# On the odd cores the normalised x is turned by transposing DMAs from tile 10 on, in place of TensorE and VectorE

## The edit

On an odd core the tiles 10 to 31 of x are no longer turned by TensorE (`transposes`) and copied by VectorE. SyncE issues one transposing DMA for each of them, from `xn` into `xT` in SBUF, in the same queue as the loads of x: the turn of tile u is issued when tile u is normalised, ahead of the load that waits for the same tile. Whoever reads `xT` or overwrites `xn` waits on the DMA's semaphore, one of two by the tile's parity. Tiles 0 to 9 and the even cores stay as they were. The diff's core:

```diff
@@ -49,6 +49,8 @@
                        else [(0, 4), (4, 4), (8, 4), (12, 4), (16, 2)])
         self.nb = len(self.blocks)
         self.nx4 = 24 if odd else 12
+        self.tdma = 10 if odd else NX
+        self.turned = min(self.tdma, self.nk)
         self.ffn = [6, 8] if odd else [6, 6, 6]
         self.foff = [sum(self.ffn[:b]) for b in range(len(self.ffn))]
@@ -396,6 +398,14 @@
     return c.xs[u % 2], S[f"xin{u % 2}"], 16 * (K.nx4 // 4 + (u - K.nx4) // 2 + 1)
 
 
+def x_turned(E, K, S, u):
+
+    if u < K.tdma:
+        E.wait_ge(S["tfree"], u + 1)
+    else:
+        E.wait_ge(S[f"xt{u % 2}"], 16 * ((u - K.tdma) // 2 + 1))
+
+
 def alloc(nc, c, plans):
     def sb(name, off, cols, dt):
         return nc.alloc_sbuf_tensor_at(name, [128, cols], dt, offset=off)
@@ -583,7 +593,9 @@
                 E.wait_ge(S["vd"], 5 * (m - 2) + 3)
         if r == 0:
             E.wait_ge(S["wv2"], 16)
-            E.wait_ge(S["tfree"], NX)
+            E.wait_ge(S["tfree"], K.turned)
+            x_turned(E, K, S, NX - 2)
+            x_turned(E, K, S, NX - 1)
         elif r == 6:
             E.wait_ge(S["vt"], 2)
             E.wait_ge(S["vx"], 4 * m + 1)
@@ -639,7 +651,7 @@
         if n >= 6:
             E.wait_ge(S["vfree"], n - 5)
         if u >= 0:
-            E.wait_ge(S["tfree"], u + 1)
+            x_turned(E, K, S, u)
         else:
             E.wait_ge(S["xsd"], 1)
         b = (2 + n % 6) * 512
@@ -676,9 +688,9 @@
     for u, q in K.pro[1]:
         vjob(u, q)
     for u in range(NPRO, NX):
-        if u + 1 < K.nk:
+        if u + 1 < K.turned:
             transposes(u + 1)
-        elif u + 1 < NX:
+        elif u + 1 < NX and not odd:
             foreign(u + 1)
         for uu, q in K.it[u]:
             vjob(uu, q)
@@ -1002,11 +1017,11 @@
     xstats(0)
     xstats(1)
     for u in range(NX):
-        if u < K.nk:
+        if u < K.turned:
             E.wait_ge(S["tfull"], u + 1)
             E.tensor_copy(xT[:, :, u * 128:(u + 1) * 128],
                           c.psb[:, 0:2048].rearrange("p (i t) -> p i t", i=16)).then_inc(S["tfree"], 1)
-        else:
+        elif not odd:
             E.wait_ge(S["nrm"], u + 1)
         if u + 2 < NX:
             xstats(u + 2)
@@ -1540,8 +1558,10 @@
     def lnorm(u):
         m = u % NMV
         E.wait_ge(S["rst"], u + 1)
-        if u >= 2:
+        if u >= 2 and (not odd or u - 2 < K.tdma):
             E.wait_ge(S["tfull"], u - 1)
+        elif u >= 2:
+            x_turned(E, K, S, u - 2)
         E.activation(c.xn[u % 2][:], x_tile(c, K, S, u)[0][:], AF.Identity, scale=c.rs[:, m:m + 1],
                      bias=c.nm[:, m:m + 1]).then_inc(S["nrm"], 1)
@@ -1929,16 +1949,32 @@
 def sp_program(E, K, c, S):
     odd = K.odd
     d = c.dram
+    xT = c.xT[odd][:].rearrange("p (i t) -> p i t", i=16)
     x, vscr, ascr, yscr, out = (d[n].ap() for n in ("x", "vscr", "ascr", "yscr", "out"))
 
+
+    nt = K.tdma
+
+    def x_turn(upto):
+        nonlocal nt
+        while nt < upto:
+            E.wait_ge(S["nrm"], nt + 1)
+            if nt == K.tdma:
+                E.wait_ge(S["tfree"], K.tdma)
+            E.dma_start_transpose(xT[:, :, nt * 128:(nt + 1) * 128], c.xn[nt % 2][:]).then_inc(S[f"xt{nt % 2}"], 16)
+            nt += 1
 
     for u in range(NX):
         if 4 <= u < K.nx4 + 2:
+            x_turn(min(u - 3, NX))
             E.wait_ge(S["nrm"], u - 3)
         elif u >= K.nx4 + 2:
+            x_turn(min(u - 1, NX))
             E.wait_ge(S["nrm"], u - 1)
         to, sem, v = x_tile(c, K, S, u)
         E.dma_start(to[:], x[u * 128:(u + 1) * 128, :]).then_inc(sem, 16)
+    if odd:
+        x_turn(NX)
 
 
     def v_load(h):
```

More of the change, by code:

```diff
@@ L731, in scores @@
                 E.wait_ge(S["vd"], 5 * NVP)
-            E.wait_ge(S["tfree"], K.nk)
+            E.wait_ge(S["tfree"], K.turned)
+            if odd:
+                x_turned(E, K, S, NX - 2)
+                x_turned(E, K, S, NX - 1)
         if g >= 2:
@@ L1021, in v_weights @@
         E.wait_ge(S["wv3"], 16)
-        E.wait_ge(S["tfull"], NX)
+        x_turned(E, K, S, NX - 2)
+        x_turned(E, K, S, NX - 1)
         E.tensor_tensor(c.vT1[:], B12, B11, op=ALU.subtract).then_inc(S["vt"], 1)
@@ L1034, in v_sum @@
         S1, S2, S3, S4 = (t[:].rearrange("p (i t) -> p i t", i=8) for t in c.vS)
+        x_turned(E, K, S, 2 * m)
+        x_turned(E, K, S, 2 * m + 1)
         if m > 0:
```

## The program it belongs to

```python
def _layernorm(x, axis=-1, eps=1e-5):
    m = jnp.mean(x, axis=axis, keepdims=True)
    v = jnp.var(x, axis=axis, keepdims=True)
    return (x - m) / jnp.sqrt(v + eps)

def attn(x, Wq, Wk, Wv, Wo):                 # x: (4, 4096, 2048), 16 heads
    q, k, v = (x @ Wq), (x @ Wk), (x @ Wv)   # each to (B, T, 16, 128)
    scores = jnp.einsum('bthd,bshd->bhts', q, k)
    scores = scores * jnp.tril(jnp.ones((T, T)))
    a = jax.nn.softmax(scores / T ** 0.5, axis=-1)
    return jnp.einsum('bhts,bshd->bthd', a, v).reshape(B, T, 2048) @ Wo

def ffn(x, gate_w, up_w, down_w, gate_s, up_s, down_s):   # 2048 -> 5632 -> 2048
    g = jnp.einsum('th,ih->ti', x, gate_w) * gate_s
    u = jnp.einsum('th,ih->ti', x, up_w) * up_s
    return jnp.einsum('ti,hi->th', jax.nn.silu(g) * u, down_w) * down_s

x = x + _layernorm(attn(_layernorm(x)))
x = x + _layernorm(ffn(_layernorm(x)))
```

## Baseline

| | |
|---|---|
| time, median of 3 runs | 3437.89 us (3434.61 to 3934.46) |
| time of the profiled execution | 3437.57 us |
| its span, slowest core (core 7) | 3436.0 us |
| spans of the even cores | 3371.7, 3364.0, 3367.7, 3365.1 us |
| spans of the odd cores | 3434.1, 3432.9, 3431.0, 3436.0 us |
| TensorE, VectorE, ScalarE, GpSimd busy | 98%, 62%, 38%, 10% of the span |
| stage 1 on core 7: first product of `vproduct` | 291.4 us |

### Its profile

The page is one execution under the profiler, slowest core; times in us unless marked ns, Lnnn a source line. Parts: engine busy times, 40 slices in busy tenths (PEclk is TensorE's granted clock), DMA queues, the critical chain, the costliest instruction groups (busy, mean ns, idle before and its releaser), DMA issues.

```text
span 3436.0 us, 53729 instructions; the slowest of 8 cores (3364.0 to 3436.0 us)
## 1 busy us (share of the span) xinstructions
PE 3353.0 (98%) x17564; PEld 1668.3 (49%) x17564; DVE 2147.3 (62%) x2850; ACT 1305.4 (38%) x1704; POOL 349.6 (10%) x674
## 2 busy tenths in 40 slices
PE   6999999999999999999989999999999999999997
PEld 3544444555555555555534456666444444444443
DVE  4454436888888888877785776666446444343536
ACT  3441016777777777777762221111001121111001
POOL 1110001111111111111111211111000000000001
PEclk9999999999999999999999999999999999999998
DMA  8553139777877666566865569766887776545557
GB/s 236 156 158 64 44 74 112 138 139 132 140 135 141 142 134 142 130 141 110 98 161 188 194 227 277 248 224 219 237 270 230 229 223 203 153 153 148 156 151 276
DMA packets 223653, 578.26 MB, mean 168 GB/s; under 512 B 109776, under 2 KB 109776, under 8 KB 195024
## 3 DMA queue, kind: packets, MB, share of 16 engines
q1 hardware_dynamic: 130672, 402.74, 37.6%
q0 software_dynamic: 21984, 148.91, 24.2%
q10 hardware_dynamic: 70720, 23.08, 2.6%
HBM read 544.26 MB, written 210.76 MB: 220 GB/s over the span
## 4 chain that ended last, share of the span: by engine, by line
PE 93%; DVE 2%; DMA 2%; issue 1%; ACT 1%; POOL 0%; SPq 0%; DVEq 0%; ACTq 0%; POOLq 0%
PE ps L888 27%; PE ps L718 18%; PE ps L941 13%; PE ps L758 9%; PE ps L738 8%; PE ps L605 6%; PE ps L833 6%; PE ps L649 5%; DMA xs<-x 2%; DVE acc L1110 1%; PE ps L614 1%; DVE st L980 0%; PE ps L808 0%; DMA yl<-yscr 0%; ACT xn L1545 0%
## 5 line engine op out<-in xcount | busy, mean ns | idle before, releaser
L1636 ACT ACTIVATE P<-ps 128x1024 bf16<-128x1024 f32 (+2 forms) x752 | 738.3, 984 | 352.4 <-PE ps L738 274.6
L1110 DVE TENSOR_TENSOR acc<-acc,P 128x1024 f32<-128x1024 f32 (+4 forms) x752 | 743.9, 989 | 78.6 <-POOL P L1888 8.8
L718 PE MATMUL ps<-xT_o,wr_o 128*128 128x512 bf16 (+1 forms) x3072 | 748.6, 370 | 2.1
L888 PE MATMUL ps<-z,gw 128*128 128x512 bf16 x2464 | 532.0, 379 | 0.0
L718 PEld LDWEIGHTS ps<-xT_o,wr_o 128*128 128x128 bf16 x3072 | 297.5, 98 | 310.4 <-issue 9.0
L758 PE MATMUL ps<-P,vh 128*128 128x512 bf16 (+1 forms) x1760 | 433.0, 340 | 7.1 <-POOL P L1888 6.1
L738 PE MATMUL ps<-qh_o,kh 128*128 128x512 bf16 (+1 forms) x1760 | 433.1, 340 | 4.8 <-ACT P L1636 4.1
L888 PEld LDWEIGHTS ps<-z,gw 128*128 128x128 bf16 x2464 | 241.1, 98 | 290.7
L941 PE MATMUL ps<-dw,F 128*128 128x512 bf16 x1232 | 267.2, 379 | 0.0
L758 PEld LDWEIGHTS ps<-P,vh 128*128 128x128 bf16 x1760 | 170.4, 98 | 173.7 <-issue 13.6
L888 PE MATMUL ps<-z,gr 128*128 128x384 bf16 x1408 | 239.7, 326 | 4.6 <-ACT tmp L1768 2.4
(11 more groups left out here) (160 smaller groups left out, 2997.5 us busy)
## 6 DMA issues: line engine op xcount, KB each, us to landing
guc<-gu POOLq DMA_DIRECT2D x44, 1024.0 KB, 11.4
gr<-guc SPq DMA_DIRECT2D x44, 1024.0 KB, 8.4
gw<-sgu SPq DMA_DIRECT2D x88, 512.0 KB, 4.5
dw<-sdw SPq DMA_DIRECT2D x80, 512.0 KB, 4.8
sgu<-gs POOLq DMA_DIRECT2D x66, 512.0 KB, 5.8
gw<-guc SPq DMA_DIRECT2D x66, 512.0 KB, 5.1
dw<-dwc SPq DMA_DIRECT2D x60, 512.0 KB, 5.1
dwc<-dw POOLq DMA_DIRECT2D x22, 1024.0 KB, 15.2
```

The lines of the kernel that those rows point to most:

```text
L718: t = E.matmul(c.ps[:, b:b + w], c.wr[odd][n % 3][:, i * 128:(i + 1) * 128], xT[:, i, src:src + w], start=i == 0, stop=i == 15)
L888: t = E.matmul(c.ps[:, bk:bk + w].rearrange("p (t c) -> p t c", c=128), wt[:, gu * 1024 + k * 128:gu * 1024 + (k + 1) * 128], zf[:, k], st ...
L1110: E.tensor_tensor(c.acc[:, dst:dst + w], c.acc[:, dst:dst + w], P[:, src:src + w], op=ALU.add).then_inc(S["zs"], 1)
L1636: E.activation(c.P[g % 6][:, 0:nc], c.ps[:, b:b + nc], AF.Exp, scale=1.0 / 64.0).then_inc(S["edone"], 1)
```

## On the chip

Run time stayed within half a per cent, up by 0.44%.

The changed kernel takes 3454.27 us against 3436.99 us for the kernel before (medians of seven runs each). The ratio is 1.0044 with a 95% interval of 1.0032 to 1.0055; it leaves out the runs in which one die showed a lower clock and a time some per cent longer, as both kernels have them. The time lies within the range that the prediction gave, but it moved the other way: 6 to 11 us were to be won, and some 15 were lost (0.44% of 3437 us).

A forecast was written before the change was run, and what follows sets the result against it. TensorE was taken to bound the odd cores' first stage, and the odd cores the time. Savings of 19.6 + 4.4 less 13 to 18 us leave 6 to 11 us: 3430 us predicted, range 3415 to 3485 us.

The forecast's parts named there:

- 19.6 us of products: Odd cores' first stage: 22 tiles no longer turned by TensorE at 0.89 us each take 19.6 us off it.
- the middle of the stage: Odd cores' first stage: two buffers give about 13.8 us for two tiles, transfer and ScalarE need 8 to 9; pace holds.
- the last six tiles: End of odd cores' first stage: loads start late behind turns, 16 to 18.6 us per two tiles against 13.8; gives back 8 to 18.
- some 6 us to landing: Each 512 KB turn in the queue of x loads: some 6 us to landing, the load behind it 3 to 6 us later.
- VectorE's copies: Odd cores' first stage: the copies of turned tiles were not on the path; no gain counted for them.
- the old wait: TensorE's 4.4 us wait for a normalised tile in the odd cores' first stage, behind a slow x load; expected to go.
- The slower case that was named: Odd cores: turns take 15 us rather than 6, two tiles 18 us, time near 3490 us; slower by over 2%: chance 0.15.

## Afterwards

### Why the prediction was wrong

It said: TensorE saves 19.6 us of products, the middle of the stage keeps its pace, the last six tiles give back 8 to 18 us because their loads of x start late behind a turn, and 6 to 11 us are won. Measured was a loss of 0.44% (0.32 to 0.55%), some 15 us.

**The main cause of the loss: the turn of the last tile runs beside two loads of V's weights.** TensorE turns a tile in 0.89 us. The transposing DMA of tile 31 met two 1 MB loads that GpSimd started 2.1 us before and 0.4 us behind it, landed after 15.4 us, and left TensorE waiting 9.65 us on core 5 (9.7 to 11.0 on the four odd cores) with the job of that tile. When the job of tile 30 was done, the changed kernel was 3.0 us ahead of the one before (265.1 against 268.1 us, mean of the odd cores); the wait for tile 31, 10.5 us, and 2.1 us of slower products behind it turned that into a stage 9.6 us longer. With these two loads held until that turn had landed, and all 22 turns in place, it landed after 5.4 us, the stage ended 11.0 us earlier, and the kernel took 0.9991 (0.9980 to 1.0002) of the time before: the whole loss was gone. With only tiles 26 to 31 turned by DMA the stage ended at 298.4 us as with all 22, against 288.8 before, with 11.35 us of the 15.7 us of waits at the last tile (core 5). This is the step that failed first: the sum had no term for it. It gave every turn some 6 us to landing and looked at what stood ahead of a turn in its queue, never at what another queue did at that time. The Trainium skill, "DMA: Bandwidth & Descriptors", section "Issuing engines are not separate DMA queues", says that issuing from several engines brings no separate DMA engines; the trace agrees, since with two loads issued by GpSimd beside it a transfer of SyncE's took 15.4 us in place of 5.4.

**Right, but eaten: the 19.6 us of products.** They did go, and VectorE's copies were not on the path. With the last turn out of the way the kernel is still no more than 0.2% faster; the other waits for turned tiles, 16 to 18 us on each odd core, and 3 to 4 us of slower products took the gain.

**Wrong: the middle of the stage holds.** With only tiles 10 to 25 turned by DMA, 14.2 us of products were left out and the stage ended 1.9 us later than before (290.7 against 288.8). The step that failed is that a turn was taken as one transfer of some 6 us in a pipeline with room for 13.8. By the packet times a turn takes the DMA engines an estimated 3.5 us and a load of x 3.4 us, 6.9 us a tile against TensorE's 6.91, and stores of V come on top. Between 130 and 200 us SyncE's queue alone took 91.4% of the engines' time, the issue of a turn was held 5 to 7 us, and the turns took a median of 9.3 us to land. When less was asked of the DMA engines, the job of tile 30 was done earlier: with the stores of V cut to an eighth by 2.9 us, with plain copies of the same bytes, some 2.4 us each, by 4.3 us. So part of the price is that of transposing. The stage as a whole ended 1 and 5.8 us earlier. Waits are not all of it: with tiles 10 to 25 alone they come to 9.4 us on average, and the old wait grew by 1.4 us; that is less than the 14.2 us left out. The rest went into slower products behind the waits, told below. "DMA: Bandwidth & Descriptors", section "Latency and other measured facts", in the Trainium skill gives 261 GB/s for a transposing DMA with a non-contiguous middle dimension. The trace does not reach it: 0.52 MB in the estimated 3.5 us are 150 GB/s, in a busy queue, and the measurement decides.

**Right in kind, too large: the last six tiles.** They were to give back 8 to 18 us because their loads of x stand behind a turn. Apart from the last turn, TensorE waited for them 4.4 us in the changed kernel (0.77, 2.14 and 1.50 us on core 5) and 4.4 us where only those tiles are turned by DMA. The sum itself had a slip here: it took off 13 to 18 us where its own pieces gave 8 to 18, so by its terms 6 to 16 us were to be won.

**Missing: the clock behind a wait.** Ninety-six products took 22.57 us behind a wait of 2.96 us and 22.86 behind one of 9.65, against 20.9 at full clock (32 took 7.07 us, each further 32 adds 6.91); the granted clock was 0.91 and 0.87 in these stretches of 40 us, 1.00 before. Between 278 and 280 us, behind the longest wait, it was 0.50, the lower of the two levels (1.2 GHz). Not every wait was followed by this: the 32 products behind one of 2.73 us took 7.07. With 1.5 us at 212.53, 0.3 at 226.12 and 1.7 at 242.50 it comes to 7.1 us. For core 5 the sum closes nearly: 24.9 of waits and 7.1 of slower products, less 19.6 of products and 2.5 of the old wait, make 9.9 us; the stage ended 10.9 us later. Where only tiles 10 to 25 were turned by DMA the slower products cost 4.8 us more than before on average, and without them the middle would have won some 3 us.

**Open: what came after the stage.** Of 14.1 us by which the odd cores' spans grew, 4.5 arose later, part of it waits for gate weights of 1.7 to 2.7 us that no core had before. It goes with how late the stage ended rather than with the number of turns: 3.8 us more with six turns and a stage 9.6 us late, 1.1 us more with twenty-two turns and a stage in time, and 1.8 us more with no turn at all and 26 unused products, 3.8 us late. These are differences of single executions, the last two of them no larger than what cores of one kernel differ by, and why a late odd core loses more later was not traced.

The slower case that was named (a turn of 15 us for every tile, 3490 us, which lay outside the stated range) did not come: that duration came at the last tile, and 13.6 us once beside another load of weights; the median was 7.8 us. That the time fell into the range of 3415 to 3485 us says little, as the range was wide enough for either sign.

### What to carry to other kernels

Work moved from a full engine to DMA is free only if its engine time fits beside what the queue already carries in one period; compare that sum with the period first, and the time to landing second. Then look at the last item of the pipeline by itself: it has nothing behind it to hide its landing, and whatever another queue starts at that moment, such as the next stage's weights, lengthens it. Here the wait for that one item was worth more than all the rest of the change.

### What the runs showed of the hardware

- A transposing DMA of 128 x 2048 bf16 from SBUF to SBUF took an estimated 3.5 us of all 16 engines beside loads and stores (2080 packets), a plain copy in 256-byte pieces to the same place about 2.4 us. With little beside it, the transposing one landed in 4.3 to 5.4 us on core 5, beside 2 MB of weights in 15.4 us, and a plain copy beside the same weights in 14.7.
- Beside busy DMA engines SyncE was held in the issue itself: the issue of a turn took 1.4 us at the least and 11.1 us at the most. With plain copies, themselves issued in 0.60 us, the hold of 5 to 6 us passed to the load behind them in the middle of the stage. The 11.1 us fell on the last turn, with what stood before it in its queue landed and two loads of GpSimd's beside it; with these loads held back its issue took 2.4 us.
- Behind some waits TensorE ran at half its clock for a few microseconds: sixteen products took 5.30 us in place of 3.62 behind a wait of 3.79 us.
- The profile's share of the DMA engines can exceed 1: it was 1.17 between 140 and 180 us.
